# A graph layer's node features, worked out among the last edge tiles of the layer before

### Which function is being tuned?

```python
def _gat_layer(h, W, attn_l, attn_r, bias, src, dst):
    feat = (h @ W.T).reshape(-1, H, HID)            # N x 256
    el = jnp.einsum('nhd,hd->nh', feat, attn_l)
    er = jnp.einsum('nhd,hd->nh', feat, attn_r)
    e = jax.nn.leaky_relu(el[src] + er[dst], NEG_SLOPE)
    ...                                             # softmax over the edges of each target: a
    out = jax.ops.segment_sum(a[:, :, None] * feat[src], dst, num_segments=N)
    return jax.nn.relu(out + bias.reshape(1, H, HID)).reshape(-1, H * HID)
...
h = _gat_layer(h, W1, al1, ar1, b1, src, dst)
h = _gat_layer(h, W2, al2, ar2, b2, src, dst)
```

### Which lines change?

The stage `second_features` goes. Its work is placed among the last 32 edge tiles of layer 1 (the last batch), at tile numbers fixed when the program is built: a group of four node blocks (512 columns) may be rectified once the edge tile is done after which no edge of these nodes can come. What cannot be placed before the last tile follows it. The product goes into three PSUM banks that the last batch does not use (before: four banks), and the copies have six buffers (before: eight).

```diff
+def complete_after(j):
+    return -(-(E - N + P * (j + 1)) // P)
+
+RECTIFIED_AT = {}
+for _m in range(len(NODE_CHUNKS)):
+    _s = max(0, complete_after(4 * _m + 3) + 3 - (ET - TPB))
+    RECTIFIED_AT.setdefault(min(_s, TPB), []).append(_m)
+FEATURES_AT = {t: [] for t in range(TPB + 1)}
+for _j in range(NT):
+    _s = max(max(0, complete_after(4 * (_j // 4) + 3) + 4 - (ET - TPB)), 1 + 5 * _j // 7)
+    FEATURES_AT[min(_s, TPB)].append(_j)
...
 def edges(c, layer):
...
+        HELD_FE = 6
+        if layer == 1:
+            fe = [sb(f"fe_next{i}", [P, ROW]) for i in range(HELD_FE)]
+            start_i = sb("start_next", [P, NT], I32)
+            p_fe = [p_e, p_carry, p_w[0]]
...
             def _(sp):
...
+                if layer == 1:
+                    for j in range(NT):
+                        sp.wait_ge(fe_ready, j + 1)
+                        sp.dma_start(d["table2"][j * P:(j + 1) * P, :], fe[j % HELD_FE][:]).then_inc(stored[j % HELD_FE], 16)
...
             def _(pool):
...
+                if layer == 1:
+                    pool.wait_ge(start_ready, 1)
+                    for j in range(NT):
+                        n = TAIL if j == NT - 1 else P
+                        pool.wait_ge(fe_ready, j + 1)
+                        pool.nop(nofuse=True)
+                        nc.gpsimd.indirect_dma_start(
+                            out=d["er_start2"], out_offset=bass.IndirectOffsetOnAxis(ap=start_i[0:n, j:j + 1], axis=0),
+                            in_=fe[j % HELD_FE][0:n, D + HEADS:ROW], in_offset=None).then_inc(scattered[j % HELD_FE], 16)
...
             def _(dve):
+                def features(j):
+                    if j >= HELD_FE:
+                        dve.wait_ge(stored[j % HELD_FE], 16 * (j // HELD_FE))
+                        dve.wait_ge(scattered[j % HELD_FE], 16 * (j // HELD_FE))
+                    dve.wait_ge(fe_done, j + 1)
+                    V.tensor_copy(fe[j % HELD_FE][:], p_fe[j % 3][:, 0:ROW]).then_inc(fe_ready, 1)
...
                             fix(old + 1, of[0], of[1] + 1, at[u + 1])
                         for step in steps.get(2 * p + 1, ()):
                             step()
+                        if layer == 1 and not ahead:
+                            for j in FEATURES_AT.get(2 * p - 2, []) + FEATURES_AT.get(2 * p - 1, []):
+                                features(j)
                     if not ahead:
                         at = bases(ET - 2, 2)
                         fix(ET - 2, q, TPB - 2, at[0])
                         fix(ET - 1, q, TPB - 1, at[1])
+                        if layer == 1:
+                            for t in range(TPB - 2, TPB + 1):
+                                for j in FEATURES_AT[t]:
+                                    features(j)
...
             def _(act):
+                def rectify(m):
+                    act.wait_ge(fixed, min(ET, complete_after(4 * m + 3)) + RING)
+                    o, w = NODE_CHUNKS[m]
+                    for a in range(2):
+                        i = A(c.acc[:, a, o:o + w], c.acc[:, a, o:o + w], ACT.Relu, bias=c.gat_b[:, 0, a:a + 1])
+                    i.then_inc(h_ready, 1)
...
                         if s in steps:
                             steps[s]()
+                        if layer == 1 and not ahead:
+                            for m in RECTIFIED_AT.get(s, ()):
+                                rectify(m)
...
             def _(pe):
+                def features(j):
+                    pe.wait_ge(h_ready, j // 4 + 1)
+                    if j < 3:
+                        pe.wait_ge(prep_by_act, by_act(NB - 1, "fades"))
+                    else:
+                        pe.wait_ge(fe_ready, j - 2)
+                    for k in range(2):
+                        m = M(p_fe[j % 3][:, 0:ROW], c.acc[:, k, j * P:(j + 1) * P], c.gext2[:, k, :], start=k == 0,
+                              stop=k == 1)
+                    m.then_inc(fe_done, 1)
...
                         if s in steps:
                             steps[s]()
+                        if layer == 1 and not ahead:
+                            for j in FEATURES_AT.get(s, ()):
+                                features(j)
...
-def second_features(c):
...
             edges(c, 1)
-            second_features(c)
             edges(c, 2)
```

More of the change, by code:

```diff
@@ L674, in _ @@
                 tile(NT - 1, 0, ahead=0)
+NODE_CHUNKS = [(o, min(512, NT * P - o)) for o in range(0, NT * P, 512)]
+def complete_after(j):
[8 more added lines that the diff above has]
+    FEATURES_AT[min(_s, TPB)].append(_j)
 def edges(c, layer):
@@ L742, in edges @@
         loaded = sems(nc, ctx, *(f"batch_in{i}_{layer}" for i in range(2)))
+        HELD_FE = 6
[3 more added lines that the diff above has]
+            p_fe = [p_e, p_carry, p_w[0]]
+            h_ready, start_ready, fe_done, fe_ready = sems(nc, ctx, "h_ready", "start2_ready", "fe2_done", "fe2_ready")
+            stored = sems(nc, ctx, *(f"fe2_stored{i}" for i in range(HELD_FE)))
+            scattered = sems(nc, ctx, *(f"er2_scattered{i}" for i in range(HELD_FE)))
         DVE_PREP = ["same", "cut", "e0", "leak", "run_max", "node_max", "last_max", "carried", "brought", "carry",
@@ L785, in _ @@
                     load(2 * k + 1, 1)
+                if layer == 1:
+                    for j in range(NT):
+                        sp.wait_ge(fe_ready, j + 1)
+                        sp.dma_start(d["table2"][j * P:(j + 1) * P, :], fe[j % HELD_FE][:]).then_inc(stored[j % HELD_FE], 16)
+                    for r in range(HELD_FE):
+                        sp.wait_ge(stored[r], 16 * len(range(r, NT, HELD_FE)))
             @block.gpsimd
@@ L803, in _ @@
                             ).then_inc(gathered[q], 16)
+                if layer == 1:
[7 more added lines that the diff above has]
+                            in_=fe[j % HELD_FE][0:n, D + HEADS:ROW], in_offset=None).then_inc(scattered[j % HELD_FE], 16)
+                    for r in range(HELD_FE):
+                        pool.wait_ge(scattered[r], 16 * len(range(r, NT, HELD_FE)))
             @block.vector
@@ L1010, in _ @@
                 V.memset(carried[:, 0:1], -BIG).then_inc(cleared, 1)
+                if layer == 1:
+                    V.tensor_copy(start_i[:], c.start[:]).then_inc(start_ready, 1)
                 dve.wait_ge(cleared, 5 if layer == 1 else 4)
@@ L1074, in _ @@
                 batch(NB - 1, 1, False)
+                if layer == 1:
+                    for m in RECTIFIED_AT[TPB]:
+                        rectify(m)
             @block.tensor
@@ L1147, in _ @@
                 batch(NB - 1, 1, False)
-NODE_CHUNKS = [(o, min(512, NT * P - o)) for o in range(0, NT * P, 512)]
+                if layer == 1:
+                    for j in FEATURES_AT[TPB]:
+                        features(j)
 def rectify(act, c, layer, h_ready):
```

### Where does the old version spend its time?

The page is one execution under the profiler, slowest core; times in us unless marked ns, Lnnn a source line. Parts: engine busy times, 40 slices in busy tenths (PEclk is TensorE's granted clock), DMA queues, the critical chain, the costliest instruction groups (busy, mean ns, idle before and its releaser), DMA issues. The chain is left out here.

```text
span 3219.4 us, 60793 instructions
## 1 busy us (share of the span) xinstructions
PE 2224.5 (69%) x10978; PEld 1807.6 (56%) x10978; DVE 2210.7 (69%) x8249; ACT 1045.2 (32%) x2727; POOL 1866.1 (58%) x1977
## 2 busy tenths in 40 slices
PE   3899994366666666666680566666666666659979
PEld 2566663255556556565560555565665555536658
DVE  2677774577777777777752677777777777777732
ACT  0455552133333333333330233333333333413313
POOL 0122223777777777777547777777777777115413
PEclk7899997677777777777795777777777777769979
DMA  6111112444444444444224444444444444151002
GB/s 126 36 45 46 43 48 90 112 113 112 112 113 112 112 112 112 113 112 112 76 78 131 112 112 113 112 112 112 112 113 112 112 112 110 51 171 44 0 21 73
DMA packets 178781, 303.19 MB, mean 94 GB/s; under 512 B 55647, under 2 KB 121441, under 8 KB 178066
## 3 DMA queue, kind: packets, MB, share of 16 engines
q0 software_dynamic: 84864, 228.80, 26.6%
q1 hardware_dynamic: 92434, 72.56, 7.8%
q10 hardware_dynamic: 1280, 0.01, 0.0%
HBM read 268.12 MB, written 33.08 MB: 94 GB/s over the span
## 5 line engine op out<-in xcount | busy, mean ns | idle before, releaser
L800 POOL DMA_INDIRECT rows<-table,idx_now x1664 | 1579.2, 949 | 506.9 <-issue 472.8
L1133 PE MATMUL p_part<-window,scaled 128*128 128x128 f32 x6656 | 1244.4, 353 | 228.4 <-DVE scaled L942 159.4
L1133 PEld LDWEIGHTS p_part<-window,scaled 128*128 128x128 f32 x6656 | 1111.9, 255 | 319.7 <-ACT acc L1060 170.0
L1060 ACT ACTIVATE acc<-p_part 128x254 f32 x1664 | 637.3, 383 | 1202.6 <-PE p_part L1133 1109.0
L942 DVE TENSOR_TENSOR scaled<-rows,p_w 128x512 f32<-128x512 f32 x832 | 565.2, 679 | 55.6 <-ACT fades L1046 55.6
L952 DVE SCALAR_TENSOR_TENSOR acc<-acc,fades,p_part 128x1 f32 x3328 | 555.1, 207 | 18.1 <-ACT acc L1060 9.5
L938 DVE TENSOR_TENSOR window<-p_w,rel 128x256 f32<-128x256 f32 x832 | 348.9, 419 | 113.6 <-PE p_part L1133 65.7
L1084 PE MATMUL p_e<-ident,el 128*128 128x128 f32 x52 | 20.9, 402 | 346.5 <-ACT el L1036 346.5
L463 POOL DMA_INDIRECT er_start<-fe,start_i x49 | 49.2, 1005 | 308.0 <-DVE fe L548 308.0
L1084 PEld LDWEIGHTS p_e<-ident,el 128*128 128x128 f32 x52 | 8.8, 169 | 355.4 <-issue 355.4
L829 DVE TENSOR_TENSOR e<-p_e,er_now 128x128 f32<-128x128 f32 x52 | 15.2, 292 | 268.9 <-PE p_e L1084 268.9
(11 more groups left out here) (237 smaller groups left out, 2528.0 us busy)
## 6 DMA issues: line engine op xcount, KB each, us to landing
rows<-table,idx_now POOLq DMA_INDIRECT x1664
table<-fe SPq DMA_DIRECT2D x98, 132.0 KB, 1.8
x_rows<-jx SPq DMA_DIRECT2D x49, 128.0 KB, 2.2
x<-x_rows SPq DMA_DIRECT2D x49, 128.0 KB, 2.0
x<-in_x SPq DMA_DIRECT2D x48, 128.0 KB, 2.1
jx<-in_x SPq DMA_DIRECT2D x48, 128.0 KB, 2.4
out<-y SPq DMA_DIRECT2D x48, 128.0 KB, 1.7
dst_i<-in_dst_seq SPq DMA_DIRECT2D x52, 65.0 KB
```

What stands on the lines that cost most here:

```text
L800: nc.gpsimd.indirect_dma_start(out=rows[q][:, s, :], out_offset=None, in_=d[f"table{layer}"], in_offset=bass.IndirectOffsetOnAxis(ap=idx_n ...
L1060: A(c.acc[:, :, bass.ds(at[s % 8] + 1, P - 1)], p_part[s % RING][:, 0:2 * P].rearrange("p (a n) -> p a n", a=2)[:, :, 1:P], ACT.Copy).then ...
L1133: m = M(p_part[s % RING][:, a * P:(a + 1) * P], scaled[:, at, s % 2, a * P:(a + 1) * P], window[:, at, s % 2, :], start=True, stop=True)
```

### What were the times without the change?

| what | us |
| --- | --- |
| time, median of 3 runs | 3223.27 (3221.46 to 3224.06) |
| the profiled execution's own time | 3221.39 |
| its span in the trace | 3219.4 |
| TensorE matmul busy | 2224.5 (69%) |
| VectorE busy | 2210.7 (69%) |
| GpSimd busy | 1866.1 (58%) |
| ScalarE busy | 1045.2 (32%) |

### Faster or slower?

The kernel now needs 0.6% less time.

| | before | changed |
| --- | --- | --- |
| time, median of 6 runs | 3222.37 us (3220.45 to 3224.06) | 3203.01 us (3201.79 to 3204.61) |
| span of the profiled execution | 3219.4 us | 3202.3 us |
| TensorE, VectorE, ScalarE, GpSimd busy | 2224.5, 2210.7, 1045.2, 1866.1 us | 2219.2, 2208.7, 1045.9, 1867.2 us |

The ratio is 0.994, with a 95% interval of 0.9928 to 0.9953: 19.4 us faster. The work is the same (the busy times differ by 5.3 us at most); it was moved.

What follows compares the result with a forecast made beforehand. The prediction took coupled in-order TensorE and VectorE queues as the bound: 67 us for the batch, about 3 at its start and 16 behind the last fix, 86 us against 100, so 14 us faster: 3208 us, from 3196 to 3219.

Steps and rivals of the forecast that it cites:

- the scatters limited the old stage: Stage between the layers: of its 74 us GpSimd is the limit, 49 scatters making 62 us while VectorE waits for buffers.
- the way there is to start them earlier: Last batch of layer 1: scatters start some 2 to 4 us into it, beside edge tiles needing no GpSimd.
- the floor: Last batch to layer 2's read: 62 us of scatters and 7 us after them, about 72 us, 28 us less.
- a loop of TensorE and VectorE: Last batch: in-order queues couple copies, fixes and products, so a pair was put at 4.2 us, 67 us in all.
- 3.8 us that the prediction had for TensorE's work alone: Pair of edge tiles in the last batch: 1.16 us plus 2.6 us for about 2.8 feature blocks.
- 16 us: Behind the last fix: five to eight feature blocks, the backlog of scatters and 7 us of landing, together 16 us.

### Why was the prediction right, and where its steps failed?

The main cause of the 19.4 us: GpSimd's row of 49 scatters, 61 to 63 us long, sets the end of this stretch in both kernels, and the change lets it begin 24.0 us earlier, beside the last edge tiles, which need no GpSimd. Times here are counted from one event that stands in all kernels: ScalarE picks `el` for the last batch of edge tiles. The first scatter moved from 53.3 to 29.4 us and layer 2's first read from 122.6 to 102.7. When the same work began eight edge tiles later, the first scatter came 7.8 us later and the read 8.0 us later, and the kernel took 3211.09 us. With half of each feature product left out TensorE had 15.1 us less to do, and the time stayed at 3203.44 us.

**That the scatters limited the old stage: right.** The prediction read it from 0.97 us a scatter with 0.30 us of issue, and from VectorE's waits for buffers that scatters held. Without the scatters the kernel before took 3200.57 us, 23.1 us less. The Trainium skill says, under "DMA Instruction — SWDGE (GPSIMD)" of "Perfetto Trace Analysis", that the interval shown for such a DMA ends when its descriptors have been written, not when the data has moved. The trace agrees: 0.97 us is shown for a scatter, and the median from issue to landing is 2.2 us. For the sum the step from one scatter to the next counts, 1.27 us, since scatters in flight overlap.

**That the way there is to start them earlier: right.** The direction follows from it. That 3208 us (3196 to 3219) came near the measured 3203.01 us is in part luck, as the steps below show.

**"I don't expect the floor": wrong.** The floor was the row of scatters as the limit of the changed kernel. The prediction set it aside and took a loop of TensorE and VectorE, at 4.2 us a pair of edge tiles with its 2.8 feature blocks, as the limit. That price was too high: a pair took 3.54 us (five pairs from 1625.06 to 1642.75), less than even the 3.8 us that the prediction had for TensorE's work alone. GpSimd needs 3.6 us for 2.8 scatters, so it had no time to spare, and its row ran almost without a gap: only one scatter waited over a microsecond after the first one (1.75 us). The two paces lie close together. With the scatters left out, the last copy ended no earlier (88.0 us against 87.5), so the scatters did not hold the feature blocks back; but the last scatter started 4.7 us after that copy had ended. Which of the two carried the end is shown with half of each feature product left out: the read came only 0.8 us earlier, and VectorE then waited 7.9 us for the scatters' buffers.

**The floor itself was mis-sized.** It was put at 72 us from the start of the last batch: 2 to 4 us to the first scatter, 62 of scatters, 7 to layer 2's read. From the end of the batch's first scaling (1609.14 us in the changed kernel) it was 7.1 + 62.7 + 10.6 = 80.4 us, against 100.6 for the same stretch before (from 1608.47 us). The first scatter was late because ScalarE rectified three groups of nodes in one go, 3.77 us; the first product was ready at 1613.2, but VectorE's copy stood behind a fix (its addition to a tile's first node) that waited 2.5 us for ScalarE, and ended at 1615.5. The end, from the start of the last scatter to the read, took 7.9 us before and 10.6 with the change, for a reason that stays open (see below).

**Two errors in the sum cancelled in part.** For the batch up to its last fix the forecast had 70 us, 67 for the pairs and 3 at the start; from the end of the first scaling it took 58.6. Behind the last fix the forecast had 16 us: the remaining blocks, the scatters still in line and the way to the read. It took 21.9: 11.3 us to the start of the last scatter, and the 10.6 from there to the read. 86 us were forecast and 80.4 measured.

**What the interleaving of the other engines gives.** With the scatters left out on both sides the change is worth 8.9 us, each kernel against the kernel before on its own chip (23.1 us less for the kernel before without scatters, 32.1 less for the changed one). So some 10 of the 19.4 us are there only because the scatters now run beside edge tiles. The scatters still cost the changed kernel 12.7 us by the same count (12.5 in the traces). That time lies behind the last copy: layer 2's read comes 2.2 us after its end without them and 15.2 with them. The fence between the stages is not the source: with it gone, but every feature block behind the last edge tile, the kernel took 3227.43 us, 0.11% more than before. There the last fix came 5.4 us later, with ScalarE's ReLU as the only work added before it, and the first copy, which no longer waited for the stage to open, gained 3.9 us.

### What carries over to other kernels?

When a stage is moved beside another one, look first for the engine with a fixed row of small operations, and write the new end as start of that row, plus its length, plus what follows its last operation; TensorE at 93% of a stretch (55.4 of 59.5 us here) did not set its end, while GpSimd, which did, showed only 65% (38.8 us): its idle 7.8 us before the first scatter and the 0.3 us of issue before each of the others do not count as busy. Removing some of a suspected limit's work (half of each product) told the two apart in one run; shifting the row's start without changing any work showed that the end follows it. An operation put early on an in-order engine has a price where it stands: by the timeline, three groups of ReLU at the start of the batch held back the first scatter. No run moved them, so what that costs in the end is not shown.

### What did the runs show of the hardware that was not expected?

After the last scatter the stage takes long to close. In the changed kernel the last scatter is issued at 1679.01 and lands 3.5 us later, and then the trace shows no work and no transfer for some 7 us until layer 2's read at 1689.57; before the change the figures were 3.4 and 4.5 us (the lines give the DMA, its count and the us from issue to landing, changed and before).

```profile
er_start<-fe_next,start_next POOLq DMA_INDIRECT x1, 3.5
er_start<-fe,start POOLq DMA_INDIRECT x1, 3.4
```

All four kernels with the scatters in the merged stage took 10.4 to 10.7 us from the last scatter to the read, against 7.9 us before; both kernels without scatters read 2.2 us behind their last copy. So the time comes with the scatters and GpSimd's final waits for them, which were left out together; but what fills it, and why it is 2.7 us longer in the merged stage, was not tried.

The Trainium skill gives, in "Anatomy of one DMA — SWDGE (gpsimd) path" of "DMA: Bandwidth & Descriptors", about 2.0 us as the fixed cost of one such DMA. The median of 2.2 us to landing in the changed kernel agrees with it, and so landing is only a part of the 10.6 us behind the last one.
